# Window attention with group normalisation: tokens go into the scores as they were loaded, and a tile is pooled in one maximum

**Profiler page.** How to read it: one execution, slowest core, us unless ns; L and a number is a source line. 1 busy time by engine, 2 the same in 40 slices (tenths; PEclk the granted TensorE clock), 3 DMA queues, 4 the chain that set the end, 5 groups by cost and what they waited for, 6 DMA issues and landing times.

```text
span 582.4 us, 21020 instructions; the slowest of 8 cores (573.9 to 582.4 us)
## 1 busy us (share of the span) xinstructions
PE 415.3 (71%) x9046; PEld 344.4 (59%) x7830; DVE 471.1 (81%) x810; ACT 286.6 (49%) x580; POOL 337.8 (58%) x608
## 2 busy tenths in 40 slices
PE   0010000000587999999999899999999999999995
PEld 0000000000256888888878688888888888888874
DVE  2689977899956889888878688888888888888856
ACT  1000000000036677776767476767767767677662
POOL 7000000000038788888877678888888888888841
PEclk9999999999979999999999899999999999999998
DMA  8999999999915789899998958887988887889656
GB/s 249 338 347 343 347 321 344 345 346 344 314 53 118 188 205 233 213 230 212 234 242 206 228 167 233 225 238 210 221 252 216 209 251 218 232 226 228 193 159 191
DMA packets 82869, 140.80 MB, mean 242 GB/s; under 512 B 9682, under 2 KB 59220, under 8 KB 76884
## 3 DMA queue, kind: packets, MB, share of 16 engines
q1 hardware_dynamic: 81648, 138.45, 83.3%
q10 hardware_dynamic: 1124, 1.01, 0.8%
HBM read 76.50 MB, written 25.17 MB: 175 GB/s over the span
## 4 chain that ended last, share of the span: by engine, by line
PE 64%; DMA 17%; DVE 11%; SPq 2%; issue 2%; ACT 2%; POOL 1%; DVEq 0%; POOLq 0%; ACTq 0%
PE ps L736 55%; DMA stat_x<-stat_source 16%; DVE stats L534 8%; PE ps L745 5%; PE ps L859 4%; SPq L261 1%; DMA vw<-folded_v 1%; DVE folded_v L566 1%; DVE stats L464 1%; SPq L257 1%; ACT folded_v L696 1%; SPq L239 1%; ACT folded_k L688 0%; DVE x_buf L595 0%; ACT scores L702 0%
## 5 line engine op out<-in xcount | busy, mean ns | idle before, releaser
L688 ACT ACTIVATE folded_k<-ps 128x1024 f32<-128x1024 f32 (+1 forms) x128 | 96.8, 808 | 97.0 <-PE ps L736 97.0
L534 DVE BATCH_NORM_STATS2 stats<-stat_x 128x6 f32<-128x512 f32 x192 | 117.0, 677 | 28.5 <-DMA stat_x<-stat_source 28.3
L566 DVE TENSOR_TENSOR folded_v<-ps,folded_v 128x768 f16<-128x768 f32 (+1 forms) x128 | 91.0, 752 | 22.9 <-ACT folded_v L696 22.9
L736 PEld LDWEIGHTS ps<-ph,vw 96*128 96x128 f16 (+1 forms) x2048 | 77.4, 104 | 27.1 <-issue 26.1
L736 PE MATMUL ps<-ph,vw 96*128 96x64 f16 (+1 forms) x2048 | 91.7, 196 | 0.9 <-DVE pl L589 0.8
L736 PE MATMUL ps<-wkv 128*128 128x384 f16 x56 | 14.0, 421 | 109.1 <-DVE stats L534 109.1
L377 POOL TENSOR_TENSOR rstd<-spread,power 128x2 f32<-128x2 f32 x1 | 0.8, 842 | 149.4 <-DVE spread L549 149.4
L745 PE MATMUL ps<-pl,vw 96*128 96x64 f16 (+1 forms) x1024 | 82.2, 193 | 0.0
L656 ACT ACTIVATE kh_a<-pooled,shift,rstd 128x128 f16<-128x128 f32 x2 | 1.0, 492 | 158.7 <-DVE shift L554 158.7
L736 PE MATMUL ps<-kv,wq 32*128 32x128 f32 x1536 | 75.9, 288 | 2.9 <-DVE folded_v L566 1.6
L696 ACT ACTIVATE folded_v<-ps 128x768 f16<-128x768 f32 (+1 forms) x128 | 76.2, 648 | 1.5 <-DMA vw<-folded_v 0.9
(11 more groups left out here) (105 smaller groups left out, 989.9 us busy)
## 6 DMA issues: line engine op xcount, KB each, us to landing
stat_x<-stat_source SPq DMA_DIRECT2D x46, 1024.0 KB, 21.8
vw<-folded_v SPq DMA_DIRECT2D x384, 96.0 KB, 3.6
x_buf<-x SPq DMA_DIRECT2D x64, 384.0 KB, 6.0
y<-x_buf SPq DMA_DIRECT2D x63, 384.0 KB, 4.3
stat_x<-stat_source SPq DMA_DIRECT2D x8, 256.0 KB, 19.2
wkv<-Wkv ACTq DMA_DIRECT2D x1, 384.0 KB, 11.8
wq<-Wqt ACTq DMA_DIRECT2D x1, 256.0 KB, 16.3
y<-x_buf SPq DMA_DIRECT2D x1, 256.0 KB, 2.2
```

Source lines behind the costliest of these rows:

```text
L534: last = nc.vector.bn_stats(stats[span][:, at:at + 6], stat_x[k][:, BN * b:BN * b + BN])
L566: nc.vector.tensor_tensor(t[:, heads, 1], view, t[:, heads, 0], ALU.subtract).then_inc(v_fv, 1)
L688: last = nc.scalar.activation(to, given, ACT.Copy)
L736: return nc.tensor.matmul(o, left, right, start=start, stop=stop, skip_group_check=True)
```

**Old kernel.**

| | before |
|---|---|
| median of 3 runs (lowest to highest) | 581.36 us (581.17 to 582.4) |
| the profiled execution, its time and its span | 582.4 us |
| busy over the span: PE / VectorE / ScalarE / GpSimd | 415.3 / 471.1 / 286.6 / 337.8 us |
| busy from 350 to 450 us, the same order | 100.00 / 86.28 / 72.17 / 85.40 us |
| DMA engines' busy share, 0 to 155 us; 350 to 450 us | 0.98 (331 GB/s); 0.86 (229 GB/s) |
| end of the last `bn_stats` | 160.6 us |
| pooling a tile, 350 to 450 us: L481; L490 | mean 544 ns; 618 ns |
| a maximum over 384 elements (`top`, L572) | mean 547 ns |
| `z_a`; one half of `z_b` (L332), 350 to 450 us | mean 763 ns; 559 ns |
| issue of a load of `x` in SyncE's queue | 0.43 to 0.47 us in most tiles, 1.5 us in some |

**Task.**

```python
def _gn(v, G=32, eps=1e-5):
    B_, H_, W_, C_ = v.shape
    g = v.reshape(B_, H_, W_, G, C_ // G)
    m = jnp.mean(g, axis=(1, 2, 4), keepdims=True)
    s = jnp.var(g, axis=(1, 2, 4), keepdims=True)
    return ((g - m) / jnp.sqrt(s + eps)).reshape(v.shape)

# _L0_conv_ref: WS 8, DR 2, HD 32, 6 heads, SHIFT 4, NQ 64, NK 16
x = jnp.roll(x, (-SHIFT, -SHIFT), axis=(1, 2))
xw = x.reshape(b, nh, WS, nw, WS, c).transpose(0, 1, 3, 2, 4, 5)
xd = xw.reshape(b, nh, nw, DP, DR, DP, DR, c).max(axis=(4, 6))
q = (xq @ Wq + bq)    # 64 queries of a window
k = (xd @ Wk + bk)    # 16 keys: maxima of 2 x 2 tokens
v = (xd @ Wv + bv)
attn = jnp.einsum('hbwpc,hbwqc->hbwpq', q * scale, k) + bias
attn = jnp.where(mask, -jnp.inf, attn)
out = jnp.einsum('hbwpq,hbwqc->hbwpc', softmax(attn), v)
out = out @ Wo + bo   # rolled back afterwards
result = x + _L0_conv_ref(_gn(x), ...)
```

**Patch.** The scores take the tokens as loaded. A is read from `x_buf`; for B a second transfer (`load_b`) brings the 256 columns of B into a buffer `x_b` with all 8 windows on partitions 0 to 63, above the row of ones. The normalisation of the queries' side moves into the query weights: once, after the statistics, TensorE multiplies Wq with the diagonal of `rstd` and the column `shift` (`scale_queries`), and VectorE adds the bias column; `z_a` and `z_b` and their GpSimd operations are gone. The weights are loaded as Wq and a padded bias (192 and 256 KB) in place of the padded transpose (256 KB). Of the sixteen warm-up matmuls eight stand ahead of `scale_queries` and two behind it. The order of tokens in a window is such that the four neighbours of a pooled token are adjacent, and a tile is pooled by one `tensor_reduce` (128 x 768 to 128 x 192) in place of two `tensor_tensor` maxima. GpSimd's and VectorE's other work keeps its order. Left out of the diff are only declarations of semaphores.

```diff
--- before.py
+++ after.py
@@ -41,6 +41,7 @@
 KV = 3 * 128
 ZB = CB + 1
+ZQ = C + 1
 QUARTERS = 128 // GROUPS
@@ -58,7 +59,7 @@
 WARM = ((CHUNKS - 4, 24), (CHUNKS - 2, 12))
-WARM_MEAN, WARM_KEYS, WARM_FOLDS = 1, 16, 3
+WARM_MEAN, WARM_ROWS, WARM_KEYS, WARM_FOLDS = 1, 8, 2, 3
 ZS = 4
 AHEAD = 6
 SLOTS = 10
@@ -71,6 +72,7 @@
 P_S = 0
 P_K = 384
 P_O = 768
+P_Q = 1024
 P_T = 1536
 P_N = P_T
 P_X = 2048
@@ -112,7 +114,7 @@
     return 0 <= n < STEPS
-def attention_kernel(nc, x, stat_source, wkv, wqt, wo, bv, bo, key_bias, rel_bias, masks, out):
+def attention_kernel(nc, x, stat_source, wkv, wq, bq, wo, bv, bo, key_bias, rel_bias, masks, out):
     with ExitStack() as ctx:
         def sb(name, shape, dt=F32):
@@ -126,8 +128,7 @@
         x_buf = pair("x_buf", [128, TX], count=SLOTS)
-        z_a, z_b = (pair(n, [128, TOK], count=ZS) for n in ("z_a", "z_b"))
-        pool_half = sb("pool_half", [128, WB + WH, 2, NK])
+        x_b = pair("x_b", [128, TOK], count=ZS)
         pooled = pair("pooled", [128, NK, WB + WH])
         pooled_a, pooled_b = (pair(n, [128, NK, WB]) for n in ("pooled_a", "pooled_b"))
@@ -144,7 +145,9 @@
         wkv32, wkv16 = sb("wkv32", [128, 2, KV]), sb("wkv16", [128, 4, KV], F16)
-        wq32, wo32 = sb("wq32", [128, 2, PX]), sb("wo32", [128, 2, C])
+        wq_rows, rstd_rows = sb("wq_rows", [128, 2, C]), sb("rstd_rows", [128, 2, PX])
+        query_bias, wq32 = sb("query_bias", [128, 2, PX]), sb("wq32", [128, 2, PX])
+        wo32 = sb("wo32", [128, 2, C])
         value_bias = sb("value_bias", [128, 2])
         key_bias32 = sb("key_bias32", [1, KV])
         key_bias16 = sb("key_bias16", [128, KV], F16)
...
@@ -228,6 +233,14 @@
                 if n >= SLOTS:
                     sp.wait_ge(s_o[k], 16 * (n // SLOTS))
                 sp.dma_start(x_buf[k][:], x[n]).then_inc(s_x[k], 16)
+
+            def load_b(n):
+
+                k = n % ZS
+                if n >= ZS:
+                    sp.wait_ge(p_s, n - ZS + 1)
+                sp.dma_start(x_b[k][0:CB].rearrange("c (h t) -> c h t", h=2),
+                             x[n, :, 0:TB].rearrange("(h c) t -> c h t", h=2)).then_inc(s_xb[k], 16)
             def spread_values(n):
@@ -262,8 +275,11 @@
                             s_piece[(i - WHOLE) * (CHUNK // BN) + b], 16)
                 if i == CHUNKS - STAT_BUFS:
                     load(0)
+            sp.wait_ge(g_const, 1)
             for n in range(1, AHEAD):
                 load(n)
+                if n <= ZS:
+                    load_b(n - 1)
             for j in range(STEPS + 3):
                 if inside(j):
                     spread_values(j)
@@ -271,6 +287,8 @@
                     store(j - 3)
                 if inside(j + AHEAD):
                     load(j + AHEAD)
+                if j > 0 and inside(j + ZS - 1):
+                    load_b(j + ZS - 1)
             for k in range(SLOTS):
                 stores = len(range(k, STEPS, SLOTS)) + (k == (STEPS - 1) % SLOTS)
                 sp.wait_ge(s_o[k], 16 * stores)
@@ -289,8 +307,9 @@
                 done(nc.gpsimd.affine_select(out=view, in_=view, compare_op=op, fill=fill, base=base,
                                              pattern=pattern, channel_multiplier=cm))
-            for t in z_b:
+            for t in x_b:
                 done(nc.gpsimd.memset(t[CB:ZB, :], 1.0))
+            done(nc.gpsimd.memset(rstd_rows[:], 0.0))
             done(nc.gpsimd.memset(key_bias16[:], 0.0))
             done(nc.gpsimd.memset(out_bias[:], 0.0))
             done(nc.gpsimd.memset(power[:], -0.5))
@@ -325,8 +344,7 @@
                 done(nc.gpsimd.memset(ones_pairs[r:r + 2, :], 1.0))
             nc.gpsimd.memset(deviation[:], 0.0).then_inc(g_const, 1)
-            halves = [(slice(CB * h, CB * h + CB), slice(WH * h, WH * h + WH), slice(TB * h, TB * h + TB))
-                      for h in range(2)]
+            halves = [(slice(CB * h, CB * h + CB), slice(WH * h, WH * h + WH)) for h in range(2)]
             def affine(to, given, rows, column):
                 return nc.gpsimd.tensor_scalar(to, given, rstd[rows, column:column + 1], shift[rows, column:column + 1],
@@ -343,19 +361,8 @@
                 affine(pooled_a[n % 2][:], pooled[n % 2][:, :, WH:], slice(0, 128), 0).then_inc(g_keys, 1)
             def keys_b(n, half):
-                own, cols, _ = halves[half]
+                own, cols = halves[half]
                 affine(pooled_b[n % 2][0:CB, :, cols], pooled[n % 2][own, :, 0:WH], own, 1).then_inc(g_keys, 1)
-
-            def tokens_a(n):
-
-                pool.wait_ge(s_x[n % SLOTS], 16 * (n // SLOTS + 1))
-                if n >= ZS:
-                    pool.wait_ge(p_s, n - ZS + 1)
-                affine(z_a[n % ZS][:], x_buf[n % SLOTS][:, TB:], slice(0, 128), 0).then_inc(g_z, 1)
-
-            def tokens_b(n, half):
-                own, _, cols = halves[half]
-                affine(z_b[n % ZS][0:CB, cols], x_buf[n % SLOTS][own, 0:TB], own, 1).then_inc(g_z, 1)
             def low_keys_a(n):
                 k = n % 2
@@ -376,40 +383,31 @@
             pool.wait_ge(v_var, 1)
             nc.gpsimd.tensor_tensor(rstd[:], spread[:], power[:], ALU.pow).then_inc(g_rstd, 1)
             pool.wait_ge(g_rstd, 1)
+
+            nc.gpsimd.tensor_scalar(rstd_rows[:, 0, 0:CA], ident[:], rstd[:, 0:1], None, ALU.mult).then_inc(g_rows, 1)
+            nc.gpsimd.tensor_scalar(rstd_rows[0:CB, 1, CA:C], ident[0:CB, 0:CB], rstd[0:CB, 1:2], None,
+                                    ALU.mult).then_inc(g_rows, 1)
             pool.wait_ge(v_shift, 1)
-
-            tokens_a(0)
-            tokens_b(0, 0)
-            pool.wait_ge(g_z, 2)
-            tokens_b(0, 1)
-            pool.wait_ge(g_z, 3)
+            nc.gpsimd.tensor_copy(rstd_rows[:, 0, C:ZQ], shift[:, 0:1]).then_inc(g_rows, 1)
+            nc.gpsimd.tensor_copy(rstd_rows[0:CB, 1, C:ZQ], shift[0:CB, 1:2]).then_inc(g_rows, 1)
+
             for j in range(EARLY - 4, STEPS):
-                new, low, ready = inside(j + 4), inside(j + 3) and j + 3 >= EARLY, inside(j + 2) and j + 2 > 0
+                new, low = inside(j + 4), inside(j + 3) and j + 3 >= EARLY
                 if low:
                     low_keys_a(j + 3)
                 if new:
                     keys_a(j + 4)
                     keys_b(j + 4, 0)
-                if ready:
-                    tokens_a(j + 2)
-                    tokens_b(j + 2, 0)
                 if low:
                     pool.wait_ge(g_low, 2 * (j + 3 - EARLY) + 1)
                 if new:
                     pool.wait_ge(g_keys, 3 * (j + 4 - EARLY) + 2)
-                if ready:
-                    pool.wait_ge(g_z, 3 * (j + 2) + 2)
-                if new:
                     keys_b(j + 4, 1)
-                if ready:
-                    tokens_b(j + 2, 1)
                 if low:
                     low_keys_b(j + 3)
                     pool.wait_ge(g_low, 2 * (j + 3 - EARLY) + 2)
                 if new:
                     pool.wait_ge(g_keys, 3 * (j + 4 - EARLY) + 3)
-                if ready:
-                    pool.wait_ge(g_z, 3 * (j + 2) + 3)
                 if inside(j):
                     scale_probs(j)
                     pool.wait_ge(g_probs, j + 1)
@@ -426,8 +424,8 @@
             def constants():
-                dve.wait_ge(s_weight, 16 * 3)
-                for w32 in (wo32, wkv32, wq32):
+                dve.wait_ge(s_weight, 16 * 4)
+                for w32 in (wo32, wkv32, wq_rows, query_bias):
                     done(nc.vector.tensor_scalar(w32[:], w32[:], UP, None, ALU.mult))
                 done(nc.vector.tensor_copy(wkv16[:, 0:4:2, :], wkv32[:]))
                 done(nc.vector.tensor_tensor(wkv16[:, 1:4:2, :], wkv32[:], wkv16[:, 0:4:2, :], ALU.subtract))
@@ -472,27 +470,17 @@
                 dve.wait_ge(v_span, 3 * span + 2)
                 nc.vector.tensor_scalar(to[:, 2:3], to[:, 2:3], count, None, ALU.mult).then_inc(v_span, 1)
-            def pool_rows(n):
+            def pool_keys(n):
                 dve.wait_ge(s_x[n % SLOTS], 16 * (n // SLOTS + 1))
-                if n:
-                    dve.wait_ge(v_pool, n)
-                view = x_buf[n % SLOTS][:].rearrange("p (w m n) -> p w m n", m=4, n=NK)
-                nc.vector.tensor_tensor(pool_half[:], view[:, :, 0:2], view[:, :, 2:4], ALU.max).then_inc(v_half, 1)
-
-            def pool_columns(n):
-                dve.wait_ge(v_half, n + 1)
                 if 2 <= n < 2 + EARLY:
                     dve.wait_ge(v_keys, 3 * (n - 2) + 3)
                     dve.wait_ge(a_keys, n - 1)
                 elif n >= 2:
                     dve.wait_ge(g_keys, 3 * (n - 2 - EARLY) + 3)
-                nc.vector.tensor_tensor(pooled[n % 2][:].rearrange("p n w -> p w n"), pool_half[:, :, 0],
-                                        pool_half[:, :, 1], ALU.max).then_inc(v_pool, 1)
-
-            def pool_keys(n):
-                pool_rows(n)
-                pool_columns(n)
```

(52 more changed lines are left out.)

**Outcome.** Run time went up by 4.8%.

The changed kernel takes 611.88 us (median of 4 runs, 609.03 to 612.04) against 581.88 us for the kernel before in the same comparison: a ratio of 1.048, 95% interval 1.0435 to 1.0525. One of the four runs before, 599.9 us, fell in a slower state of the chip that shows whatever the kernel, and is left out of the ratio; the other three have a median of 581.36 us. The change costs about 28 us by the ratio and 30.5 us by the two medians.

A forecast was written before the change was run, and what follows sets the result against it. TensorE was taken to set the pace, 6.13 us a tile; SyncE's queue at 6.19 would add 0.06 us over 57 tiles, 3.4 us, and the start -0.2 us, giving 584.5 us, range 580.0 to 592.0.

The forecast's parts named there:

- the direction and the place: Whole kernel: slower by over 0.2%, chance 0.58, with SyncE's queue, given one more transfer a tile, as what decides.
- work taken off GpSimd and VectorE: Steady stage: z_a 0.76 us, twice z_b 0.56 us and pooling of 0.54 and 0.61 us free engines not on the path.
- The single maximum: VectorE's pooling of a tile: one maximum estimated at 0.95 us replaces two of 0.54 and 0.61 us.
- the ninth issue: SyncE's queue, every tile: issuing B's second transfer costs 0.45 to 0.6 us, 6.1 to 6.3 us in all.
- the queue's load: SyncE's queue before the change: eight transfers a tile keep it working 5.7 us of 6.13.
- their share: DMA engines: 128 KB on top of 1,344 KB a tile raises their busy share from 0.86 to 0.94.
- The fill: Before the steady stage: 0.8 us won at the keys and 0.6 us lost to weights, -0.2 us in sum.
- more weights ahead of the statistics: Start of the kernel: the statistics wait for DMA at about 340 GB/s; 192 KB more of weights cost 0.6 us.
- the scaling of the queries: After the statistics: with eight warm-up matmuls and two more, it fills about the time of the sixteen before.

**Why the kernel became slower, and where the prediction fell short.**

**The main cause, shown.** SyncE issues every transfer of a tile from one in-order queue, and issuing takes its own time, apart from the bytes. The second transfer of B adds one issue of at least 0.65 us to eight (six that spread `folded_v` over partitions as `vw`, a store and a load) that already filled most of a tile's time, and then the queue, not TensorE, sets the pace: 6.69 us a tile on core 0 where it was 6.17. Put alone into the kernel before, that transfer took it to 1.0455 times its time (1.0391 to 1.052), as much as the whole change, 1.048 (1.0435 to 1.0525). Cut to 8 KB of its 128 KB, with the issue left, it still gave 1.0408 (1.0344 to 1.0473). Issued by ScalarE with all its bytes, it gave 1.0097 (1.0057 to 1.0138), and with the transfer taken out of the change, GpSimd copying B instead, the ratio was 1.0016 (0.998 to 1.0052).

**The chain that shows it.** Two tiles of the kernel after, from its chain of waits (start, length, what; L263 is the store, L235 the load, L242 the new transfer, L252 an issue of `vw`):

```profile
342.07 0.80 ACT folded_v L687
...
343.76 0.55 DVE folded_v L557
344.31 0.88 DVE x_buf L586
345.19 1.34 SPq L263
...
346.57 0.43 SPq L235
...
347.05 0.65 SPq L242
...
350.36 0.60 SPq L252
...
351.00 4.62 DMA vw<-folded_v
...
355.70 0.82 ACT folded_v L687
```

From one `folded_v` of ScalarE to the one two tiles later, 13.63 us pass, 6.8 us a tile. TensorE isn't in it. The store, the load, the new transfer and the issues of `vw` stand in line ahead of the landing for which ScalarE waits.

The Trainium skill (Perfetto Trace Analysis, What "DMA-bound" means) names the issuing engine's sequencer, its track solid with DMA slices, as one way to be DMA-bound, apart from the DMA engines themselves. The trace agrees: between 200 and 550 us the queue waited 30.0 us before and 7.3 us after. For that case the same section advises large descriptors; here a sixteenth of the bytes in the same 128 rows was issued in the same 0.65 us, so in this kernel a transfer fewer in the queue helped, and a smaller one hardly.

**Right: the direction and the place.** The prediction said that TensorE sets the pace, that work taken off GpSimd and VectorE wins nothing in the steady stage, and that a ninth issue for each tile brings SyncE's queue to TensorE's pace or over it. GpSimd did 142.6 us less (337.8 to 195.2), and the change without the transfer, in which GpSimd still did 98.9 us less than before (238.9), gained nothing that can be told. The single maximum was estimated at 0.95 us and measures 0.94.

**Wrong: the size of the ninth issue and of the queue's load.** The prediction put the queue at 5.7 us a tile and the ninth issue at 0.45 to 0.6 us, 6.1 to 6.3 in all; it took 6.19, which is 0.06 over TensorE's 6.13, 3.4 us in sum. The traces give other terms (means from 200 to 560 us, steps over 48 tiles):
- The new issue was priced by the load of `x`, 0.45 us, and by the store, 0.59 us. It takes 0.65 us at least, and with its long ones 0.69 us in the mean on core 6, from whose rows the prediction was made, 0.84 us on core 0 and 0.73 us over the eight cores.
- The eight old issues were taken as fixed. On core 6 the mean of a `vw` issue rose from 0.668 to 0.714 us, 0.28 us for six of them, while the load's fell by 0.12 us, and the short steps between issues (under 0.15 us each) went from 0.35 to 0.44 us a tile.
- So core 6 has 5.38 + 0.35 = 5.7 us before, as the prediction had it, and 6.22 + 0.44 = 6.7 us after, where the pace of `top`, VectorE's one maximum of the scores a tile, says 6.66. Core 0 has 5.48 + 0.35 = 5.8 us before and 6.27 + 0.44 = 6.7 us after, where the pace says 6.69.

That the prediction's 5.7 us came out is in part luck: it left out 3.2 us that the queue waited for VectorE's `x_buf`, and counted 6.13 us a tile where core 6 took 6.26 us in the mean, and the two errors cancel.

The long issues decide, by a sum from the trace of after; no run took them away. By the median of each kind, nine issues and their steps on core 0 would take 6 x 0.60 + 0.59 + 0.45 + 0.65 + 0.44 = 5.7 us, which fits into TensorE's 6.13; the long ones add about 1 us a tile (6.27 for 5.29 us of issues). Before they added 0.84 us (5.48 for 4.64). A price read from the usual length of an issue leaves its share of them out.

So the queue came to 0.5 us over TensorE's pace in place of 0.06. Above the crossing every tenth of a microsecond counts in full: 56 tiles x 0.52 us is 29 us on that core. The time that was forecast, 584.5 us, assumed that the queue would just pass TensorE's pace, and the upper end, 592.0 us, 10.6 over the time before, goes with some 0.17 us a tile, 6.3 over 6.13. A queue that is 93% full (5.7 of 6.13 us) and gets a ninth piece for its eight, read as 5.7 x 9 / 8 = 6.4 us, would have given 0.28 us a tile and some 16 us, beyond the range and nearer to what came.

**The DMA engines.** The prediction counted their share to 0.94 beside the queue. The column gives 0.93 to 1.02 in three stretches after, but they weren't the limit: with those bytes on ScalarE's queue the pace was 6.19 to 6.34 us a tile, and with the transfer cut to a sixteenth of its bytes, on SyncE's queue and at a share of 0.80 to 0.82, it was 6.47 to 6.62.

**The fill, mis-sized in one part.** The prediction counted 0.8 us won where GpSimd no longer delays the keys. On core 0, from the first `top` to the fifth, the time fell from 25.45 us (175.88 to 201.33) to 24.64 us (180.63 to 205.27): 0.8 us, as said. It counted 0.6 us for more weights ahead of the statistics; in one execution of each the last `bn_stats` starts 1.25 us later in the mean of the 8 cores (161.5 for 160.25 us), which one execution can't tell from its scatter of 159 to 163 us. And it took the scaling of the queries for about as long as the warm-up matmuls that it replaces. GpSimd's small operations, of which two are shown, and TensorE's matmuls stand in a row in the trace of after (core 0):

```profile
168.27 0.60 POOL L387 TENSOR_SCALAR rstd_rows<-ident,rstd 128x128 f32<-128x128 f32 x1
168.87 0.50 POOL L388 TENSOR_SCALAR rstd_rows<-ident,rstd 64x64 f32<-64x64 f32 x1
...
169.66 3.32 PE L727 MATMUL ps<-rstd_rows,wq_rows 128*128 128x256 f32 x8
```

The matmuls take 3.32 us here, where the granted clock was 0.57 of full speed from 164 to 169 us and 0.75 from 169 to 174 us, in part at the lower of its two levels (1.2 and 2.4 GHz), and 2.47 us on core 1, where it was 1.00. From the last aggregation of the statistics to the first `top` pass 15.6 us in the mean of the eight cores, where it was 14.3 (16.5 and 13.9 on core 0). So that term is about 1.3 us and not nothing, the clock of either execution having its part in it, and small beside the 29 of the pace. The change without the transfer has that fill too and its interval holds the time before, so part of it is given back elsewhere or lies in the scatter; which, the runs don't say.

**What to carry to other kernels.**

An issuing queue is an engine: add up all its issues for one step, the long ones and the steps between them too, on the core that is fullest, and compare the sum with the pace. Here the sum was 0.90 to 0.98 of the pace on the eight cores, and one more issue of 0.67 to 0.84 us in the mean cost 0.3 to 0.5 us a tile, nearly the same with a sixteenth of its bytes. A transfer that spares compute engines which aren't on the path bought nothing; if it's wanted, issue it from another queue, as the run that lost 1% and not 5% shows.

**What the runs showed of the hardware that I had not expected.**

- The time to issue doesn't follow the bytes. 128 rows (two halves of 64) took 0.65 us at 128 KB and at 8 KB; the load of 384 KB took 0.43 to 0.47 us in most tiles and the store of 384 KB 0.59 us.
- Some issues in SyncE's queue take over 1.1 us, up to 3.3 us, in all six kernels, and they raise the mean of a `vw` issue to between 0.64 and 0.73 us where the median is 0.58 to 0.60. With the added transfer's bytes cut to a sixteenth they were rarer at three of the transfers and more frequent at `vw`. What makes them, no run here took apart.
- With the added transfer in ScalarE's queue, where it is the only issue of a tile, none of its 478 issues from 180 to 560 us on the eight cores took over 0.65 us, while in SyncE's queue, among the eight others, 36 of its 433 from 200 to 560 us took over 1.1 us.
- The cores of one launch differ in this: before, the eight issues of a tile take 5.22 us on core 1 and 5.73 on core 4, in the mean from 200 to 560 us.
- The DMA engines' busy share can stand at 1.0 while hardly anything waits for them: 1.00 and 1.01 in two stretches with the transfer on ScalarE's queue, at TensorE's pace, where ScalarE waited 1.9 us for `vw` from 200 to 550 us.
